# Macaron layer on eight cores: order of v pieces in block 0, scores in pairs, gates' copies on ScalarE, eight buffers of P

### What is the reference?

```python
# per batch element: x is (2048, 1024) float32; H = 16 heads, D = 64, chunks of CS = 64 tokens
x = x + 0.5 * ffn(layernorm(x))      # out_r = xr@Wr.T - xi@Wi.T + br; out_i = xr@Wi.T + xi@Wr.T + bi
x = x + attn(layernorm(x))
x = x + 0.5 * ffn(layernorm(x))

# attn(x):
q, k, v = split(x @ W_qkv)           # heads of 64, chunks of 64 tokens
attn = softmax(mask(q @ k.T * SCALE))            # inside a chunk, causal
out_local = attn @ v
cum_k, cum_v = exclusive cumsum over chunks of mean(k), mean(v)
cross = sigmoid(q . cum_k * SCALE)
out = (out_local + cross * cum_v * 0.5) @ W_out
```

### What does the change do?

The list PIECES and the prologue put v pieces 0 and 1 of block 0 ahead: v 0 stands before the turns of tiles 2 and 3, v 1 behind them, in place of the first halves of q1 and k1. The v pieces left in block 0 stand at f = 2, 3, 5, 6 (before: at f = 2 to 7). The scores of units 0 to 5 are made two at a time, at f = 2, 4, 6, with the softmax work, the seeding of the mask, the scaling and the turning of P in the same pairs. The four copies of kcum to glh go from VectorE to ScalarE. P has eight buffers for five.

```diff
@@ -20,7 +20,7 @@
 SCALE = 0.125
 XSLOTS = 14
 RING = 5
-PBUF = 5
+PBUF = 8
 
 NS = 4
 
@@ -46,11 +46,15 @@
 PIECES = []
 for _t in range(NS):
     PIECES += [("f1", _t, w) for w in ("r", "i", "s")]
+V_AT = [{2: 2, 3: 3, 5: 4, 6: 5}] + [{f: f - 2 for f in range(2, 8)} for _b in range(1, NB)]
+
 for _b in range(NB):
+    if _b == 0:
+        PIECES += [("v", 0, 0), ("v", 0, 1)]
     for _f in range(8):
         PIECES += [("q", _b, _f), ("k", _b, _f)]
-        if _f >= 2:
-            PIECES += [("v", _b, _f - 2)]
+        if _f in V_AT[_b]:
+            PIECES += [("v", _b, V_AT[_b][_f])]
     PIECES += [("v", _b, 6), ("v", _b, 7)]
     for _k, _t in [FFN_A[_b], FFN_B[_b]] + FFN_C[_b]:
         PIECES += [(_k, _t, w) for w in ("r", "i", "s")]
@@ -125,8 +129,8 @@
 
 
 PRO = [("T", 0), ("T", 1), ("F", 0), ("S", 0), ("T", 2), ("F", 1), ("S", 1), ("T", 3), ("F", 2),
-       ("S", 2), ("L", 0), ("F", 3), ("L", 1), ("S", 3), ("q", 0), ("k", 0), ("q", 1), ("L", 2),
-       ("L", 3), ("k", 1)]
+       ("S", 2), ("L", 0), ("F", 3), ("L", 1), ("S", 3), ("q", 0), ("k", 0), ("v", 0), ("L", 2),
+       ("L", 3), ("v", 1)]
 TURNS = [d for d in PRO if d[0] in "TL"]
 TURN_AT = {d: k for k, d in enumerate(TURNS)}
 
@@ -307,7 +311,7 @@
         s_st = {"n1": sem("s_st1"), "n2": sem("s_st2"), "n3": sem("s_st3")}
         s_kred, s_glh, s_chv, s_bd, s_ms = (sem("s_kred"), sem("s_glh"), sem("s_chv"),
                                             sem("s_bd"), sem("s_ms"))
-        s_dset = sem("s_dset")
+        s_dset, s_kcum = sem("s_dset"), sem("s_kcum")
 
         s_last = sem("s_last")
 
@@ -537,6 +541,9 @@
                     te.wait_ge(s_la, 2)
                     qk_half(what, t, 0)
                     continue
+                if what == "v":
+                    v_piece(0, t)
+                    continue
                 if what == "F":
                     te.wait_ge(s_te, t + 1)
                     if t == 0:
@@ -582,19 +589,19 @@
                 if b == 0:
                     qk_half("q", 0, 1)
                     qk_half("k", 0, 1)
-                    qk_half("q", 1, 1)
-                    scores(0, 0)
-                    qk_half("k", 1, 1)
                 else:
                     q_piece(b, 0)
                     k_piece(b, 0)
                 for f in range(1, 8):
-                    if b > 0 or f > 1:
-                        q_piece(b, f)
+                    q_piece(b, f)
+                    if f in (2, 4, 6):
+                        scores(b, f - 2)
                         scores(b, f - 1)
-                        k_piece(b, f)
-                    if f >= 2:
-                        v_piece(b, f - 2)
+                    elif f == 7:
+                        scores(b, 6)
+                    k_piece(b, f)
+                    if f in V_AT[b]:
+                        v_piece(b, V_AT[b][f])
                 scores(b, 7)
                 v_piece(b, 6)
                 v_piece(b, 7)
@@ -729,6 +736,9 @@
                     half, i4 = f // 4, f % 4
                     sc.copy(v_sb[:, i4, half * 512:half * 512 + 512], bank(d)).then_inc(s_ev, 1)
 
+                if b == 0:
+                    evict_v(0)
+                    evict_v(1)
                 for f in range(8):
                     u = 8 * b + f
                     d = ("q", b, f)
@@ -741,12 +751,16 @@
                         sc.wait_ge(s_smm, u - 1)
                         sc.wait_ge(s_kred, u - 1)
                     sc.copy(kT[:, f % 2, :], bank(d)).then_inc(s_ev, 1)
-                    if f >= 1:
+                    if f in (2, 4, 6):
+                        exp_unit(f - 2)
                         exp_unit(f - 1)
-                    if f >= 2:
-                        evict_v(f - 2)
-                    if 1 <= f < 7:
+                    elif f == 7:
+                        exp_unit(6)
+                    if f in V_AT[b]:
+                        evict_v(V_AT[b][f])
+                    if f in (2, 4, 6):
                         sc.wait_ge(s_exp, u)
+                        seed(f - 2)
                         seed(f - 1)
                     for which, t in SIDE[b].get(f, []):
                         normalise(which, t)
@@ -754,6 +768,16 @@
 
                 gate = PVt[:, 512:1024]
                 evict_v(6)
+                sc.wait_ge(s_kcum, b + 1)
+                if b > 0:
+                    sc.wait_ge(s_gate, b)
+                for hp in range(2):
+                    r = slice(hp * 64, hp * 64 + 64)
+                    for fp in range(2):
+                        o = fp * 16 + hp * 8
+                        sc.copy(glh[r, :, o:o + 8].rearrange("p (j fp) c -> p fp j c", fp=2)[:, fp],
+                                kcum[r, :, 0:8].rearrange("p (j fp) c -> p fp j c", fp=2)[:, fp],
+                                ).then_inc(s_glh, 1)
                 exp_unit(7)
                 evict_v(7)
                 sc.wait_ge(s_gate, b + 1)
@@ -933,39 +957,32 @@
                                     SUB).then_inc(s_sub, 1)
 
                 for f in range(8):
+                    if f in (2, 4, 6):
+                        soft_sub(f - 2)
+                        soft_sub(f - 1)
                     v.wait_ge(s_ev, EMPTIED["k", b, f][1])
                     if f == 0 and b > 0:
                         v.wait_ge(s_glh, 4 * b)
                     v.tensor_reduce(ksum[:, f, 1:9].unsqueeze(2),
                                     kT[:, f % 2, :].rearrange("p (c k) -> p c k", k=64),
                                     axis=AX.X, op=ADD).then_inc(s_kred, 1)
-                    if f == 7:
-                        break
-                    soft_sub(f)
-                    if f >= 1:
+                    if f in (2, 4, 6):
+                        soft_end(f - 2)
                         soft_end(f - 1)
+                    if f == 6:
+                        soft_sub(6)
                     if f in SIDE_ST[b]:
                         stats_in(SIDE_ST[b][f])
 
 
                 v.wait_ge(s_kred, 8 * b + 8)
-                d_step.up(v.tensor_tensor_scan(kcum[:].rearrange("p a b -> p (a b)"),
-                                               kone[:].rearrange("p a b -> p (a b)"),
-                                               ksum[:].rearrange("p a b -> p (a b)"),
-                                               0.0, MULT, ADD))
-                v.wait_ge(d_step.sem, d_step.n)
-                if b > 0:
-                    v.wait_ge(s_gate, b)
+                v.tensor_tensor_scan(kcum[:].rearrange("p a b -> p (a b)"),
+                                     kone[:].rearrange("p a b -> p (a b)"),
+                                     ksum[:].rearrange("p a b -> p (a b)"),
+                                     0.0, MULT, ADD).then_inc(s_kcum, 1)
+                soft_sub(7)
+                v.wait_ge(s_kcum, b + 1)
                 d_step.up(v.tensor_copy(ksum[:, :, 0:1], kcum[:, :, 8:9]))
-                for hp in range(2):
-                    r = slice(hp * 64, hp * 64 + 64)
-                    for fp in range(2):
-                        o = fp * 16 + hp * 8
-                        v.tensor_copy(
-                            glh[r, :, o:o + 8].rearrange("p (j fp) c -> p fp j c", fp=2)[:, fp],
-                            kcum[r, :, 0:8].rearrange("p (j fp) c -> p fp j c", fp=2)[:, fp],
-                        ).then_inc(s_glh, 1)
-                soft_sub(7)
                 soft_end(6)
                 soft_end(7)
 
@@ -1074,8 +1091,9 @@
 
             for b in range(NB):
                 for f in range(8):
-                    if f >= 1:
-                        scale_p(b, f - 1)
+                    if f in (3, 5, 7):
+                        scale_p(b, f - 3)
+                        scale_p(b, f - 2)
 
                     if b == 0 and 1 <= f < 5:
                         load_wo(f - 1)
@@ -1087,6 +1105,7 @@
                     for d in SIDE[b].get(f, []):
                         shift_scale(*d)
                         add_bias(*d)
+                scale_p(b, 6)
                 scale_p(b, 7)
                 if b == 0:
                     halves("n1", 6)
@@ -1155,7 +1174,8 @@
                     for t in range(4 * b - 8, 4 * b - 4):
                         store(t)
                 for f in range(8):
-                    if f >= 2:
+                    if f in (3, 5, 7):
+                        turn_p(b, f - 3)
                         turn_p(b, f - 2)
                     if b == 2 and f == 2:
                         for t in (14, 15):
```

### Where does the old version spend its time?

One profiled execution on the slowest core, in us unless ns is written; L12 is line 12 of the kernel. 1 busy time (PEld: TensorE's weight loads), 2 busy tenths in 40 slices (PEclk: granted clock), 3 DMA queues, 4 the chain that ended last, 5 costly groups with the idle time before them and its releaser, 6 DMA issues.

```text
span 364.0 us, 8505 instructions; the slowest of 8 cores (362.3 to 364.0 us)
## 1 busy us (share of the span) xinstructions
PE 341.4 (94%) x2748; PEld 164.8 (45%) x2792; DVE 245.8 (68%) x436; ACT 192.3 (53%) x373; POOL 199.1 (55%) x150
## 2 busy tenths in 40 slices
PE   4598899998999999999999999999999999999995
PEld 3455644444444444444444444444444444445442
DVE  3977587487544876684496867685396564685886
ACT  1885355545743664489233655479332658444450
POOL 6596169935211786669600786759700565930392
PEclk9999999999999999999999999999999999999999
DMA  7999999999646322316616292313607221324147
GB/s 172 281 219 161 136 150 168 129 179 139 160 67 224 71 55 52 59 32 74 100 20 241 45 181 53 73 32 59 115 2 259 39 51 32 74 43 176 31 90 287
DMA packets 79371, 41.23 MB, mean 113 GB/s; under 512 B 60384, under 2 KB 74976, under 8 KB 79328
## 3 DMA queue, kind: packets, MB, share of 16 engines
q1 hardware_dynamic: 64688, 32.03, 40.8%
q0 software_dynamic: 14496, 8.39, 18.8%
q10 hardware_dynamic: 144, 0.26, 0.2%
HBM read 25.99 MB, written 8.39 MB: 94 GB/s over the span
## 4 chain that ended last, share of the span: by engine, by line
PE 87%; DVE 4%; issue 3%; DMA 2%; ACT 1%; POOL 1%; DVEq 0%; SPq 0%; ACTq 0%; POOLq 0%
PE D L370 21%; PE D L422 15%; PE D L392 15%; PE D L411 15%; PE D L403 14%; DMA x_sb<-x_in 2%; PE D L530 1%; PE PVt L443 1%; PE SS L443 1%; DVE x_sb L832 1%; PE PVt L489 1%; POOL stage L1022 1%; PE PVt L455 1%; DVE bn L797 1%; PE PVt L502 1%
## 5 line engine op out<-in xcount | busy, mean ns | idle before, releaser
L1022 POOL TENSOR_SCALAR stage<-x_sb,negm,rstd 128x1024 bf16<-128x1024 f32 x39 | 46.7, 1197 | 76.5 <-ACT rstd L651 75.1
L1027 POOL TENSOR_TENSOR x_sb<-x_sb,bias_sb 128x1024 f32<-128x1024 f32 x32 | 75.3, 2353 | 21.4 <-ACT stage L672 17.3
L1042 POOL TENSOR_TENSOR P<-P,smr 128x512 bf16<-128x512 bf16 x32 | 33.4, 1043 | 50.8 <-DVE smr L921 50.8
L422 PE MATMUL D<-wv,ln2t 128*128 128x512 bf16 x249 | 59.0, 379 | 0.7 <-issue 0.5
L403 PE MATMUL D<-ln2t,wqk 128*128 128x512 bf16 x232 | 56.1, 379 | 0.6 <-issue 0.2
L411 PE MATMUL D<-ln2t,wqk 128*128 128x512 bf16 x232 | 55.2, 380 | 1.3 <-issue 1.3
L392 PE MATMUL D<-wo,qT 128*128 128x512 bf16 x248 | 54.8, 379 | 1.3 <-issue 0.8
L636 ACT ACTIVATE junk<-x_sb,negm 128x1024 bf16<-128x1024 f32 x28 | 32.2, 1149 | 20.4 <-DVE negm L813 20.4
L743 ACT CAST kT<-D 128x512 bf16<-128x512 f32 x32 | 18.8, 586 | 40.9 <-PE D L411 39.7
L392 PEld LDWEIGHTS D<-wo,qT 128*128 128x128 bf16 x256 | 24.8, 98 | 29.9 <-issue 0.2
L422 PEld LDWEIGHTS D<-wv,ln2t 128*128 128x128 bf16 x256 | 24.8, 98 | 29.4
(11 more groups left out here) (119 smaller groups left out, 464.7 us busy)
## 6 DMA issues: line engine op xcount, KB each, us to landing
x_sb<-x_in SPq DMA_DIRECT2D x16, 512.0 KB, 7.9
y_out<-x_sb SPq DMA_DIRECT2D x15, 512.0 KB, 3.2
wqk<-w_qk POOLq DMA_DIRECT2D x4, 1024.0 KB, 25.1
wv<-w_v POOLq DMA_DIRECT2D x2, 1024.0 KB, 30.9
wo<-w_out POOLq DMA_DIRECT2D x4, 512.0 KB, 22.1
bias_sb<-bias_in SPq DMA_DIRECT2D x1, 512.0 KB, 11.5
PT<-P SPq DMA_TRANSPOSE x32, 2.5
lnf<-stage SPq DMA_TRANSPOSE x28, 3.1
```

The costliest lines, as they stand in the source:

```text
L422: mm = te.matmul(bank(d), ln2t[:, i, i4 * 128:i4 * 128 + 128], wv[:, i, half * 512:half * 512 + 512], start=i == 0, stop=i == 7)
L1022: g.tensor_scalar(stage[:, k % 3, :], xs(t), negm[:, m:m + 1], rstd[:, m:m + 1], ADD, MULT).then_inc(s_n[which], 1)
L1027: g.tensor_tensor(xs(t), xs(t), bias_sb[:], ADD).then_inc(s_b1 if which == "n1" else s_b3, 1)
L1042: g.tensor_tensor(p3, p3, smr[:, u % 2].unsqueeze(2).broadcast_to((128, 8, 64)), MULT).then_inc(s_pn, 1)
```

### What were the times without the change?

| | us |
|---|---|
| median of 3 runs | 367.46 (365.17 to 368.06) |
| the profiled execution, its time | 365.52 |
| its span, slowest core | 364.0 (all cores 362.3 to 364.0) |

### What happened to the run time?

Change in run time: +1.3%.

The changed kernel takes 371.69 us (median of 4 runs), the kernel before, beside it, 366.57 (median of 4 runs: a fourth has joined the three of the table above). The ratio is 1.0133, 95% interval 1.0098 to 1.0167: slower by 1.3%, about 4.9 us. One run of the four (416.68 us) was disturbed and is outside the ratio; the other three are 370.39 to 372.59. The profiled execution took 372.59 us, its span on the slowest core is 371.0.

A forecast was written before the change was run, and what follows sets the result against it. The prediction took TensorE to bound the kernel. About 3 us behind in block 0, merges there included, less 1 hidden, less 1.8 from blocks 1 to 3, came near zero: 367.6 us, range 364.3 to 370.4.

The forecast's parts named there:

- TensorE's own queue and waits decide.: Whole kernel: TensorE, busy 94% of the span, is the bound; only shortening its queue or making it wait counts.
- v 4 would be reached near 65 us and its weights would land at 68.6: a stall of about 3.5 us.: Block 0, v 4 moved from f = 6 to f = 5: TensorE reaches it before its weights, stalling about 3.5 us.
- A stall costs its own length.: Block 0, unstated: the sum counted the v 4 stall at about 3.5 us, with no term for a lower clock.
- v 0 would wait 1.8 us in the prologue, and the part would come out near nothing.: Prologue of block 0: v 0 waits 1.8 us for its weights, against about 2 us of work already done.
- Making the scores two units at a time saves 2.4 us, 0.2 for each two units put together.: All blocks: twelve merges save an estimated 0.2 us each in matmul-size switches, 1.8 in blocks 1 to 3, 0.6 in block 0.
- No other new wait of TensorE.: Copies on ScalarE and further buffers of P were said to touch no wait of TensorE; no size given.
- Perhaps 1 us of the stall hidden later.: Later in block 0, existing waits may hide perhaps 1 us of the time lost.
- The weights might land some microseconds earlier.: Block 0, strongest faster case: pairs hold back transposes sharing DMA engines, giving 363.5 us; faster by over 1% had chance 0.15.

### Why was the prediction wrong?

The main cause of the loss: in block 0 the piece v 4, the first that reads the second half of the v weights, moved one step forward, from 69 us to 62.6 to 66.2 (64.7 on the slowest core), while that half lands at 65.3 to 71.2 us depending on the core. TensorE waits, up to 6.6 us, and on the seven cores that wait its clock falls to half, which costs 1.3 to 2.9 us more (1.9 on the slowest). Exchanging v 3 and v 4 in the kernel before, and nothing else, cost 1.1% (ratio 1.0112); taking the wait away from the changed kernel brought it from 1.2 to 1.3% above the kernel before to 0.15% below (0.9985, interval 0.9958 to 1.0011).

Point by point:

- *TensorE's own queue and waits decide.* Right: the loss is waits of TensorE and matmuls at a lower clock.
- *v 4 would be reached near 65 us and its weights would land at 68.6: a stall of about 3.5 us.* This is the step that failed, in size. The mechanism and the place were right (reached at 64.7 on the slowest core). The wait was 3.2 to 6.6 us on seven cores of the changed kernel and none on the eighth, and with the clock behind it the slowest core lost 8.5 us here, not 3.5. The forecast kept the landing of the kernel before; 68.6 was even the last of its eight cores (65.9 to 68.6). In the changed kernel the landings differ by 6 us and the last came at 71.2, and the time is that of the slowest core. Before, no spread of the landing cost anything: every core asked near 69, after its own landing (0.8 us after it on the closest). Added up, the forecast had 3 us behind in block 0, less 1 hidden, less 1.8 saved later, near zero; the slowest core was 9.1 us behind at the start of block 1 and won 0.5 back after it.
- *A stall costs its own length.* Said nowhere, but the sum took it so. On the slowest core the granted clock was 0.56 and 0.50 in the windows from 68 to 74 us, and the pieces behind the wait took 1.9 us more than their share; over the seven cores that waited it was 1.3 to 2.9. The Trainium skill, "TensorE: Matmul & The Clock Gate", in "Wait — 56ns, not 53.3ns?", has 426.7 ns between matmuls of 512 columns at 1.2 GHz and 215.7 at 2.4; here 3.37 us for the eight matmuls of v 4 is 421 ns each, and 1.73 us for a normal piece is 216: the trace agrees.
- *v 0 would wait 1.8 us in the prologue, and the part would come out near nothing.* The wait was 3.0 us on the slowest core and 0.3 to 2.2 on the others. With the wait ahead of v 4 removed the whole change stands at 0.9985 of the kernel before, with the scores in pairs and every v piece in its old place at 0.9965 (0.9943 to 0.9987). The intervals overlap, and the wait of the last scores (below) would explain the difference, so a loss from the moved v 0 and v 1 isn't shown, and no gain is.
- *Making the scores two units at a time saves 2.4 us, 0.2 for each two units put together.* Half of that: 0.1. The scores in pairs, with the copies and buffers but with every v piece in its old place, made the kernel 0.35% faster, 1.3 us. The Trainium skill, "TensorEngine Tiling (Array Packing)", in "Key Properties", says that changing the tiling mode drains TensorE. That agrees with the sign: a unit of 64x64 matmuls right behind another costs 0.24 us, one alone between full-size pieces 0.34, so the change of shape and back costs about 0.1, where the forecast put 0.2.
- *No other new wait of TensorE.* The forecast cleared the copies and the buffers, and no new wait of TensorE on the slowest core stands against them; it had no term for the new places of the v pieces at the end of the block. That was worth 1.0 us: in block 0 there is no v piece at f = 7 any more, so the last scores follow k 7 at once and wait 1.04 us for its copy.
- *Perhaps 1 us of the stall hidden later.* On the slowest core 9.4 us were lost by the start of the first feed-forward tile of block 0 and 9.1 at the start of block 1: 0.3 came back.
- *The weights might land some microseconds earlier.* They landed 1.1 later in the mean, and 2.6 later on the last core. Issuing the W_out loads later, at 63 us and after, brought the landing to 65.5 and the time to 368.0 us (1.0050). So the other loads in the same queue add to this wait in the changed kernel. They aren't needed for the loss, since the exchange of v 3 and v 4 alone shows one of 1.1% with the W_out loads left as they were.

Not settled: why the landing of this load differs by up to 6 us between cores of one execution, and why it came later in this kernel. The last of the eight landings was at 69.2 to 71.2 us in four executions with v 0 and v 1 moved and the W_out loads early, at 68.1 with the W_out loads early alone, and at 66.4 with v 0 and v 1 moved and the W_out loads late. Each is one execution, and no run moved v 0 and v 1 alone.

### What carries over to other kernels?

Before moving work forward, list when each load that it reads lands, on every core and not only on the profiled one, and compare with the time at which it will be asked for; a piece that runs 0.8 us behind its load has no slack, whatever the trace of waits says. On TensorE count a stall of some microseconds with the slower matmuls behind it (here 1.3 to 2.9 us behind waits of 3.2 to 6.6). When several edits come together, time the one that only orders the work apart from the one that moves the first use of a load: here the first was worth 1.3 us, and the second, as the exchange of v 3 and v 4, cost 4.

### What did the runs show of the hardware?

- The clock does not follow the length of a wait alone. After waits of 2.0, 3.2, 5.4 and 6.6 us the next v piece took 3.1 to 3.6 us instead of 1.89; after waits of 2.7, 3.45 and 3.52 us on other cores it took 1.89. The same holds for v 0 in the prologue: 3.48 us after a wait of 2.13, but 1.89 after one of 3.03. The largest loss to the clock, 2.9 us, stood behind a wait of 4.4 us; behind the longest, 6.6 us, it was 1.9.
- Loads in one queue are not served strictly one after another: with the W_out loads held back until the v weights had nearly landed, those landed 2.9 us earlier in the mean (65.5 against 68.4; in the other seven executions the mean was 66.9 to 68.4). Turning a P took less time to land as well, a median by core of 6.4 to 10.8 us against 10.9 to 12.6 in the changed kernel (the turns issued up to 80 us).
